# Splitting the resident weights on GpSimd instead of VectorE, with a new interleaving of the attention steps

## The chip, the cores and the metric

The kernel runs on one core of a Trainium2 chip. It is one program of hand-written instruction streams for the five engines: TensorE (PE; its weight loads are shown as PEld), VectorE (DVE), ScalarE (ACT), GpSimd (POOL) and SyncE (SP, which issues most of the DMAs). Each engine works through its stream in order and waits on semaphores. The metric is the device time of one execution in microseconds, lower is better.

## What is computed

One layer with two halves, on 2048 tokens of width 256, all float32:

```python
x = x + _layernorm(attn(_layernorm(x)))
x = x + _layernorm(ffn(_layernorm(x)))

# attn, per token t, 16 heads of 16
h = layernorm(x) * ln1w + ln1b
x_conv = silu(causal depthwise conv of 4 taps over tokens of h)
q, k = l2norm(h @ Wq), l2norm(h @ Wk);  v = _layernorm(h @ Wv, vnw, vnb)      # per head
i_gate, gamma, o_gate = sigmoid(x_conv @ Wig + big), sigmoid(x_conv @ Wg + bg), sigmoid(x_conv @ Wog + bog)
mem[t] = gamma[t] * mem[t-1] + i_gate[t] * k[t] * v[t]                         # a scan over tokens
out = groupnorm(_layernorm(mem) * q) * o_gate
h = x + out @ Wo
h2 = _layernorm(h)
attn = h + silu(h2 @ Wgate) * (h2 @ Wval) @ Wout                               # Wgate, Wval: 256 x 1024

# ffn: 8 experts of width 176, two per token, and a shared one of width 704
routed = sum over the two chosen experts of w * (silu(x @ w_gate) * (x @ w_up)) @ w_down
ffn = routed + sigmoid(x @ shared_gate_w) * (silu(x @ sw_gate) * (x @ sw_up)) @ sw_down
```

## The kernel before

**Tiles and stages.** The 2048 tokens are four blocks b = 0 to 3 of 512 tokens (four tiles of 128). Each block goes through attention, a dense MLP (steps `mup` and `mdn`), routing and the shared expert (`hid` and `sdn`); after the last block the 39 groups of routed tokens follow, and then the final sums. Block 0 has nothing beside it, so its attention part runs in two halves "a" and "b" (`PARTS`), two tiles each. The attention of block b + 1 is woven between the MLP and shared-expert steps of block b.

**Split products.** The MLP, the shared expert, the router and the routed experts multiply float32 numbers as three products of a high and a low part: `hi` is a rounded copy of the weight (format fp32r), `lo = weight - hi`. The weights of the MLP gate and value (`wgt`, `wvl`, 128 x 2 x 1024 each) and of the shared expert (`sup`, 128 x 2 x 1408) stay in SBUF and are split once, in the steps `split:0`, `split:1` and `split:2`. ACT makes the high part (L601, one instruction over both halves c = 0 and 1) and signals `w_hi`. DVE waits for it and makes the low part with one subtraction for each half (L1330), signalling `w_lo`; in `split:0` it also makes the low part of the router's weights (L1333, `wr_lo`). PE waits for the `w_lo` of `wgt` and `wvl` ahead of block 0's first up-product, for that of `sup` ahead of the first `hid`. SP waits for `wr_lo` ahead of the load of the routed experts' weights, since that tile lies over some of the first ones.

**GpSimd.** It prepares constants, then has one step for each tile: `q`, in which three multiplications of 128 x 256 (L566, L567, L568) scale the values and queries by the head norms' weights once ACT has squared the tile (`sq_ready`). Later it issues the indirect DMAs that scatter the tokens. L566 signals `v_scaled`, L568 `q_scaled`.

**DVE in block 0.** After the convolution (L1315, L1320: step `conv`) come the sums of squares of each tile (L1341: `q`), then `rs` (arguments L1348 to L1350, then the reciprocal root of a vector of 64 numbers per partition as eight small instructions L1084 to L1101, each waiting for the one before), `u` (four multiplications and additions on `QKV`, L1364 to L1370), `scan` (L1375, L1381), `var`, `rstd`, `norm`, `affine`, `mean`, `centre`, and so on to the output projection's sum (L1431), the second norm (`ln2`) and `h2`, whose result lets PE begin the MLP.

**What sets the order.** Nothing is scheduled at run time. `FIRST` lists, for each engine, the steps of block 0 and the first ones of block 1 (`+0`) in order. From there on `ORDER` lists the MLP, shared-expert and routing steps, and `PLACE[engine][b - 1]` tells for each of the 45 attention steps of block b ahead of which entry of `ORDER` that engine does it. The data flow is the same on all orders; they differ in what each engine's stream has in front of what.

## Time and profile before

| | |
|---|---|
| median of three runs | 586.29 us (585.4 to 588.57) |
| the profiled execution | 585.4 us, of it the span of the trace 583.7 us |
| busy, share of the span | PE 88%, DVE 69%, ACT 45%, POOL 19% |
| mean granted PE clock | 0.947 of full speed |

The span is what the profile covers; 1.7 us of the execution's time lie around it. All times in the trace count from the span's start. The shares are averages over stages in which different engines are the limit, so they are to be read by stretch: the first 75 us are block 0's attention, from about 79 us the MLP of block 0 runs beside the attention of block 1, and the last 133 us are the routed experts and the final sums.

### The profile page before, as it was taken

The page shows a single profiled execution, that of the slowest core. Times are in us where ns is not written, and L with a number is a line of the kernel's source. Part 1 is how long each engine was busy: PE and PEld are TensorE (multiplying, and loading weights), DVE is VectorE, ACT ScalarE, POOL GpSimd, SP SyncE. Part 2 cuts the span into 40 slices and gives each one's busy share as a digit, 9 for nine tenths or more (in the row PEclk, how much of TensorE's full clock was granted, in tenths as well). Part 3 has the DMA queues.
Part 4 walks back from the last instruction along what each step waited for, and adds up shares of the span by engine and source line. Part 5 has one row for each costly group of instructions (what it writes and reads, how often), then busy time and mean ns, then how long its engine had stood idle before and what let it go on. Part 6 is the DMA issues. An engine that isn't in the chain of part 4 may idle for free.

```text
span 583.7 us, 8060 instructions
## 1 busy us (share of the span) xinstructions
PE 511.3 (88%) x2408; PEld 403.1 (69%) x2408; DVE 402.1 (69%) x1221; ACT 263.1 (45%) x475; POOL 108.1 (19%) x133
## 2 busy tenths in 40 slices
PE   2970597999399999999999997999997899999981
PEld 1540464777276778876687786888876799999871
DVE  6999874699956979954858962516477576767346
ACT  3812665344565332774514147111434466666304
POOL 1510014000014230004050000040023034444300
PEclk9985789999699999999999998999998899999997
DMA  8951000010200020210010101020149134444264
GB/s 286 403 190 36 1 0 0 1 37 1 72 1 1 9 102 0 73 38 0 1 68 5 37 2 36 2 73 0 37 112 294 38 103 129 128 128 121 90 254 144
DMA packets 29548, 44.52 MB, mean 76 GB/s; under 512 B 3083, under 2 KB 24203, under 8 KB 29163
## 3 DMA queue, kind: packets, MB, share of 16 engines
q1 hardware_dynamic: 24515, 33.07, 18.0%
q0 software_dynamic: 3408, 9.38, 4.4%
q10 hardware_dynamic: 1584, 1.57, 0.9%
q8 instruction: 21, 0.34, 0.2%
q14 instruction: 20, 0.16, 0.1%
HBM read 27.67 MB, written 16.34 MB: 75 GB/s over the span
## 4 chain that ended last, share of the span: by engine, by line
PE 67%; DVE 18%; ACT 7%; DMA 4%; issue 3%; POOL 0%; ACTq 0%; POOLq 0%; SPq 0%; DVEq 0%
PE psum L838 14%; PE psum L797 11%; PE psum L799 11%; PE psum L798 11%; PE psum L869 6%; PE psum L807 3%; PE psum L893 3%; DMA RDNR<-rdn 2%; PE psum L889 2%; PE psum L1024 2%; PE psum L1007 1%; PE psum L1054 1%; DVE SM L1446 1%; PE psum L912 1%; DMA YF<-y_routed 1%
## 5 line engine op out<-in xcount | busy, mean ns | idle before, releaser
L702 ACT ACTIVATE SM<-psum 128x512 f32<-128x512 f32 (+1 forms) x56 | 33.1, 594 | 123.6 <-PE psum L799 105.3
L1446 DVE TENSOR_TENSOR SM<-SM,psum 128x512 f32<-128x512 f32 (+1 forms) x56 | 38.2, 682 | 45.6 <-ACT SM L702 45.4
L575 POOL DMA_INDIRECT x_dispatched<-XN,dest x32 | 32.1, 1004 | 156.5 <-DVE XN L1514 148.0
L838 PE MATMUL psum<-WOU,SM 128*128 128x256 f32 x256 | 60.1, 379 | 0.3 <-DVE SM L1446 0.3
L838 PEld LDWEIGHTS psum<-WOU,SM 128*128 128x128 f32 x256 | 48.0, 189 | 9.9 <-issue 2.7
L566 POOL TENSOR_TENSOR QKV<-QKV,hvec 128x256 f32<-128x256 f32 x16 | 12.6, 790 | 214.8 <-ACT IG L644 183.9
L584 POOL DMA_INDIRECT y_routed<-GO,g_dest x39 | 37.9, 971 | 67.7 <-ACT GO L772 67.4
L869 PE MATMUL psum<-WQKV,HT 128*128 128x512 f32 (+1 forms) x128 | 47.0, 516 | 3.6 <-ACT QKV L637 1.8
L838 PE MATMUL psum<-SDN,SM 128*128 128x256 f32 (+1 forms) x192 | 44.6, 381 | 0.0
L869 PEld LDWEIGHTS psum<-WQKV,HT 128*128 128x128 f32 x128 | 25.2, 201 | 24.3 <-issue 19.7
L838 PEld LDWEIGHTS psum<-SDN,SM 128*128 128x128 f32 (+1 forms) x192 | 35.8, 189 | 6.4 <-issue 1.0
L807 PE MATMUL psum<-ident,HN 128*128 128x128 f32 x64 | 13.1, 356 | 21.3 <-DVE HN L1412 16.1
L797 PE MATMUL psum<-H2H,wgtH 128*128 128x512 f32 x64 | 30.8, 481 | 0.0
L797 PE MATMUL psum<-RUPH,GXH 128*128 x78 | 28.9, 371 | 1.9 <-DVE GXL L1528 1.9
L893 PE MATMUL psum<-XC,GW 128*128 128x512 f32 x64 | 28.9, 594 | 0.9 <-ACT QKV L637 0.9
L797 PE MATMUL psum<-XTH,supH 128*128 128x512 f32 x66 | 27.7, 420 | 0.4 <-DVE SM L1446 0.4
L1528 DVE TENSOR_TENSOR GXL<-psum,GXH 128x256 fp32r<-128x256 f32 x39 | 16.5, 424 | 15.9 <-ACT GXH L759 15.9
L807 PEld LDWEIGHTS psum<-ident,HN 128*128 128x128 f32 x64 | 9.1, 177 | 25.0 <-DVE HN L1412 17.0
L799 PE MATMUL psum<-XTH,supL 128*128 128x512 f32 x66 | 26.2, 396 | 0.0
L807 PE MATMUL psum<-ident,QKV 128*128 128x128 f32 x64 | 11.2, 317 | 17.1 <-ACT QKV L615 10.3
L798 PE MATMUL psum<-XTL,supH 128*128 128x512 f32 x66 | 26.0, 394 | 0.0
L799 PE MATMUL psum<-RUPH,GXL 128*128 x78 | 25.6, 328 | 0.0
(302 smaller groups left out, 1319.6 us busy)
## 6 DMA issues: line engine op xcount, KB each, us to landing
XG<-x_dispatched SPq DMA_DIRECT2D x39, 130.0 KB, 2.6
YF<-y_routed SPq DMA_DIRECT2D x4, 1024.0 KB, 9.0
RUPR<-rup SPq DMA_DIRECT2D x1, 2816.0 KB
X<-x SPq DMA_DIRECT2D x4, 512.0 KB, 6.7
x_after_attention<-X SPq DMA_DIRECT2D x4, 512.0 KB, 2.9
QKV<-x ACTq DMA_DIRECT2D x3, 512.0 KB, 3.3
y_shared<-SH SPq DMA_DIRECT2D x3, 512.0 KB, 2.9
SHF<-y_shared SPq DMA_DIRECT2D x1, 1536.0 KB, 19.0
```

What stands on the lines that cost most here:

```text
L575: nc.gpsimd.indirect_dma_start(XD[:, :], bass.IndirectOffsetOnAxis(dest[:, i, old + j:old + j + 1], 0), XN[:, j, :], None).then_inc(dispat ...
L584: nc.gpsimd.indirect_dma_start(YD[:, :], bass.IndirectOffsetOnAxis(g_dest[:, i:i + 1], 0), GO[:, i % ORING, :], None).then_inc(go_kept[i % ...
L702: nc.scalar.activation(SM[0:rows, g % 3, 0:tb], p_pair(n)[0][0:rows, 0:tb], ACT.Silu).then_inc(silu_ready, 1)
L797: nc.tensor.matmul(dst, aH, bH, start=start, stop=False, skip_group_check=shared)
L798: nc.tensor.matmul(dst, aH, bL, start=False, stop=False, skip_group_check=shared)
L799: return nc.tensor.matmul(dst, aL, bH, start=False, stop=stop, skip_group_check=shared)
L807: last = nc.tensor.transpose(dst[:, c, j * P:(j + 1) * P], src(j)[:, c * P:(c + 1) * P], ident[:, :])
L838: last = nc.tensor.matmul(p_down[:, j // 2, (j % 2) * D:(j % 2 + 1) * D], SM[0:rows, g % 3, j * P:(j + 1) * P], weight[0:rows, m, :], star ...
L869: last = nc.tensor.matmul(q_banks(b, m)[:, part, 0:cols.stop - cols.start], HT[:, c, tok], WQKV[:, c, cols], start=c == 0, stop=c == C - 1)
L893: last = nc.tensor.matmul(g_banks(b, m)[:, o, 0:tb], GW[:, c, outs], XC[:, c, 0:tb], start=c == 0, stop=c == C - 1)
L1446: nc.vector.tensor_tensor(SM[0:rows, g % 3, 0:tb], SM[0:rows, g % 3, 0:tb], value_rows(n, rows)[:, 0:tb], ALU.mult).then_inc(hid_ready, 1)
L1528: nc.vector.tensor_tensor(GXL[:, i % 2].rearrange("p c t -> p (c t)"), g_bank(0, i)[:, 0:D], f32(GXH[:, i % 2].rearrange("p c t -> p (c t) ...
```

## The change

The subtraction that makes the low parts of `wgt`, `wvl`, `sup` and of the router's weights leaves DVE's stream and is put into GpSimd's, with the same waits and the same signals. It is the same number of instructions of the same sizes. In GpSimd's `FIRST` the steps `split:0` and `split:1` stand behind `q:3`; `split:2` stands where `ORDER` has it, in the MLP of block 0. ACT keeps the high parts, but both `split:0` and `split:1` now stand behind the gates `g:0` and `g:1` of block 0. Beside that all four tables of `PLACE` and `FIRST` are new.

```diff
--- before.py
+++ after.py
@@ FIRST
     "pe": """
-        ht:0 q:0 q:1 q:2 q:3 g:0 g:1 g:2 ut:0a ut:0b mt:0a mt:0b og:0a og:0b wo:0a wo:0b ht:+0 h2:0a h2:0b""",
+        ht:0 q:0 q:1 q:2 q:3 g:0 g:1 ut:0a mt:0a g:2 ut:0b mt:0b og:0a og:0b wo:0a wo:0b ht:+0 h2:0a h2:0b""",
     "act": """
-        ln0:2 ht:0 split:0 q:0 q:1 xs:0 q:2 q:3 g:0 g:1 mt:0a mt:0b centre:1a centre:1b fetch:+0 g:2 og:0a y0:0a og:0b
-        y0:0b ln0:+2 split:1 ht:+0 ln2:1a ln2:1b h2:0a h2:1a h2:0b h2:1b xs:+0""",
+        ln0:2 ht:0 xs:0 q:0 q:1 q:2 q:3 g:0 g:1 split:0 split:1 mt:0a mt:0b g:2 centre:1a centre:1b fetch:+0 og:0a
+        og:0b y0:0a y0:0b ln0:+2 ln2:1a ht:+0 h2:0a ln2:1b h2:1a h2:0b h2:1b xs:+0""",
     "dve": """
...
-        ln0:0 ln0:1 ln0:2 conv:0 conv:1 conv:2 conv:3 split:0 q:0 q:1 rs:0a rs:1a u:0a u:1a q:2 q:3 rs:0b rs:1b u:2a
-        u:3a u:0b u:1b u:2b u:3b scan:0a scan:1a scan:0b scan:1b var:0a rstd:0a var:0b norm:0a rstd:0b norm:0b
...
+        ln0:0 ln0:1 ln0:2 conv:0 conv:1 conv:2 conv:3 q:0 q:1 rs:0a rs:1a u:0a u:1a u:2a q:2 u:3a q:3 rs:0b rs:1b u:0b
+        scan:0a scan:1a u:1b u:2b u:3b var:0a rstd:0a scan:0b scan:1b norm:0a affine:0a affine:1a var:0b rstd:0b
...
     "pool": """
-        q:0 q:1 q:2 q:3""",
+        q:0 q:1 q:2 q:3 split:0 split:1""",
@@ gpsimd, at()
+                if stage == "split" and b == 0:
+                    k, _ = resident[m]
+                    pool.wait_ge(w_hi, m + 1)
+                    for c in range(C):
+                        nc.gpsimd.tensor_tensor(lo[k][:, c, :], raw[k][:, c, :], f32(hi[k][:, c, :]), ALU.subtract).then_inc(w_lo, 1)
+                    if m == 0:
+                        pool.wait_ge(wr_hi, 1)
+                        nc.gpsimd.tensor_tensor(wrL[:, :, :], wr[:, :, :], f32(wrH[:, :, :]), ALU.subtract).then_inc(wr_lo, 1)
@@ vector, at()
-                if stage == "split" and b == 0:
-                    k, _ = resident[m]
-                    dve.wait_ge(w_hi, m + 1)
-                    for c in range(C):
-                        nc.vector.tensor_tensor(lo[k][:, c, :], raw[k][:, c, :], f32(hi[k][:, c, :]), ALU.subtract).then_inc(w_lo, 1)
-                    if m == 0:
-                        dve.wait_ge(wr_hi, 1)
-                        nc.vector.tensor_tensor(wrL[:, :, :], wr[:, :, :], f32(wrH[:, :, :]), ALU.subtract).then_inc(wr_lo, 1)
```

In the changed kernel the lines between the two places have numbers higher by 8 (L1101 is L1109 there); those behind the second place keep theirs.

GpSimd's stream at the end of block 0's `q` steps, and at the end of block 1's, as a difference between the two kernels:

```order
 L567 TENSOR_TENSOR first_qb<-QKV,hvec 128x256
 L568 TENSOR_TENSOR QKV<-QKV,hvec 128x256
+L573 TENSOR_TENSOR wgtL<-wgtR,wgtH 128x1024 x2
+L576 TENSOR_TENSOR wrL<-wr,wrH 128x256
+L573 TENSOR_TENSOR wvlL<-wvlR,wvlH 128x1024 x2
 L566 TENSOR_TENSOR QKV<-QKV,hvec 128x256
...
+L573 TENSOR_TENSOR supL<-supR,supH 128x1408 x2
```

Five instructions come in behind block 0's last `q`, in one row, and two behind block 1's last one.

DVE's stream from the end of the convolution of block 0 to the first reciprocal root, in the kernel before:

```order
L1320 SCALAR_TENSOR_TENSOR XC<-HT,vec,XC 128x512 x6
L1330 TENSOR_TENSOR wgtL<-wgtR,wgtH 128x1024 x2
L1333 TENSOR_TENSOR wrL<-wr,wrH 128x256
L1341 TENSOR_REDUCE rr<-first_sq 128x48 x2
L1348 TENSOR_SCALAR va<-rr 128x2x16
```

and in the changed one, from the same place, and then the stretch behind the second `rs` of block 0:

```order
L1328 SCALAR_TENSOR_TENSOR XC<-HT,vec,XC 128x512 x6
L1341 TENSOR_REDUCE rr<-first_sq 128x48 x2
L1348 TENSOR_SCALAR va<-rr 128x2x16
...
L1109 SCALAR_TENSOR_TENSOR rr<-rt,rs 128x2x32
L1364 TENSOR_TENSOR QKV<-QKV,rr 128x2x256
L1375 TENSOR_TENSOR IG<-IG,psum 128x256 x2
L1381 SCALAR_TENSOR_TENSOR IG<-GA,carry,IG 128x256 x2
L1384 COPY carry<-IG 128x2
L1366 TENSOR_TENSOR QKV<-QKV,rr 128x2x256
L1368 TENSOR_TENSOR QKV<-QKV,hvec 128x2x256
```

The three subtractions are gone ahead of the sums of squares, and the scan of half a now stands between the first and the second `u` step of half b.

ACT's stream from the first convolution to the mean squares of block 0, in the kernel before:

```order
L601 ACTIVATE wgtH<-wgtR 128x2048
L637 ACTIVATE QKV<-psum 128x768
L644 ACTIVATE first_sq<-QKV 128x768
...
L658 ACTIVATE GA<-psum,vec 128x512 x2
L664 ACTIVATE SH<-psum 128x512 x2
```

and in the changed one:

```order
L656 ACTIVATE XC<-XC 128x512 x2
L645 ACTIVATE QKV<-psum 128x768
L652 ACTIVATE first_sq<-QKV 128x768
...
L666 ACTIVATE GA<-psum,vec 128x512 x2
L609 ACTIVATE wgtH<-wgtR 128x2048
L609 ACTIVATE wvlH<-wvlR 128x2048
L672 ACTIVATE SH<-psum 128x512 x2
```

The high parts of both weights come directly behind the gates, ahead of the mean squares, and the activation of the convolution comes ahead of the first projection's copy.

## Rows read from the trace of the kernel before

**Rows 1.** Busy time of each engine, from the page.

```profile
PE 511.3 (88%) x2408; PEld 403.1 (69%) x2408; DVE 402.1 (69%) x1221; ACT 263.1 (45%) x475; POOL 108.1 (19%) x133
```

**Rows 2.** Busy time by stretch: stretch, length, engines (instructions), PE clock, DMA.

```profile
26.90:60.50 33.60, 14.42 (x49) 8.12 (x47) 31.42 (x84) 8.65 (x14) 4.15 (x5) 0.70 0.36 126
...
116.50:158.00 41.50, 32.64 (x139) 24.75 (x138) 39.00 (x116) 19.68 (x29) 0.00 (x0) 0.90 0.09 28
158.00:400.00 242.00, 237.43 (x1032) 183.46 (x1033) 157.44 (x432) 101.91 (x156) 41.47 (x48) 0.98 0.08 29
```

**Rows 3.** Waits (total, times, longest): to 110 us; 26-75 us; 116-158 us.

```profile
PE psum L807 <- DVE HN L1412: 16.1, 2, 14.8
```

```profile
DVE HR L1431 <- issue: 0.3, 1, 0.3
```

```profile
PE psum L807 <- DVE HR L1431: 5.1, 1, 5.1
```

**Rows 4.** The removed instructions by line: duration ns min/median/max, starts, forms.

```profile
L1330 DVE TENSOR_TENSOR wgtL<-wgtR,wgtH x2: 1218/1218/1218, 17.7 to 18.8; 128x1024 fp32r<-128x1024 f32 x2
L1330 DVE TENSOR_TENSOR wvlL<-wvlR,wvlH x2: 1219/1220/1220, 74.6 to 75.7; 128x1024 fp32r<-128x1024 f32 x2
L1330 DVE TENSOR_TENSOR supL<-supR,supH x2: 1616/1616/1617, 126.2 to 127.8; 128x1408 fp32r<-128x1408 f32 x2
...
L1333 DVE TENSOR_TENSOR wrL<-wr,wrH x1: 949/949/949, 20.0 to 20.0; 128x256 fp32r<-128x256 f32 x1
```

**Rows 5.** DVE timeline, 21 to 36 us: start, duration, instruction, [idle before].

```profile
21.94 0.95 DVE L1341 TENSOR_REDUCE rr<-first_sq 128x48 f32<-128x768 f32 x1 [0.15 <-ACT first_sq L644]
...
23.02 0.71 DVE L1349 TENSOR_SCALAR va<-rr 128x32 f32<-128x32 f32 x1
...
26.92 1.06 DVE L1364 TENSOR_TENSOR QKV<-QKV,rr 128x512 f32<-128x512 f32 x1
28.02 1.10 DVE L1366 TENSOR_TENSOR QKV<-QKV,rr 128x512 f32<-128x512 f32 x1
...
31.16 0.17 DVE L1349 TENSOR_SCALAR va<-rr 128x32 f32<-128x32 f32 x1
...
35.42 0.69 DVE L1366 TENSOR_TENSOR QKV<-QKV,rr 128x512 f32<-128x512 f32 x1
```

**Rows 6.** POOL timeline, 1 to 30 us.

```profile
1.49 0.20 POOL L541 MEMSET centring<- 128x128 f32 x1
...
22.96 0.73 POOL L567 TENSOR_TENSOR first_qb<-QKV,hvec 128x256 f32<-128x256 f32 x1
...
26.71 0.73 POOL L567 TENSOR_TENSOR first_qb<-QKV,hvec 128x256 f32<-128x256 f32 x1
27.52 1.05 POOL L568 TENSOR_TENSOR QKV<-QKV,hvec 128x256 f32<-128x256 f32 x1
28.54 1.18 POOL L566 TENSOR_TENSOR QKV<-QKV,hvec 128x256 f32<-128x256 f32 x1
```

**Rows 7.** DVE and POOL timelines at 85 us, the same instant on both.

```profile
85.20 0.95 DVE L1341 TENSOR_REDUCE rr<-IG 128x48 f32<-128x768 f32 x1 [2.27 <-ACT IG L644]
```

```profile
85.25 0.73 POOL L566 TENSOR_TENSOR QKV<-QKV,hvec 128x256 f32<-128x256 f32 x1 [54.05 <-ACT IG L644]
```

**Rows 8.** ACT timeline around the gates and the mean squares of block 0.

```profile
32.25 0.69 ACT L658 ACTIVATE GA<-psum,vec 128x512 f32<-128x512 f32 x1 [1.03 <-PE psum L889]
41.14 0.60 ACT L664 ACTIVATE SH<-psum 128x512 f32<-128x512 f32 x1 [8.20 <-PE psum L912]
```

**Rows 9.** ACT, then DVE timeline, around the split of `sup`.

```profile
120.46 2.55 ACT L601 ACTIVATE supH<-supR 128x2816 fp32r<-128x2816 f32 x1
```

```profile
123.60 1.22 DVE L1420 TENSOR_TENSOR HN<-HN,OG 128x1024 f32<-128x1024 f32 x1
124.85 1.22 DVE L1389 TENSOR_REDUCE mu<-HN 128x64 f32<-128x1024 f32 x1
```

**Rows 10.** PE timeline, the projections of block 1.

```profile
88.56 2.85 PE L869 MATMUL psum<-WQKV,HT 128*128 128x512 f32 x8 [0.90 <-ACT QKV L637]
```

More of the change, by code:

```diff
@@ L148 @@
     "pe": """
-        ht:0 q:0 q:1 q:2 q:3 g:0 g:1 g:2 ut:0a ut:0b mt:0a mt:0b og:0a og:0b wo:0a wo:0b ht:+0 h2:0a h2:0b""",
+        ht:0 q:0 q:1 q:2 q:3 g:0 g:1 ut:0a mt:0a g:2 ut:0b mt:0b og:0a og:0b wo:0a wo:0b ht:+0 h2:0a h2:0b""",
     "act": """
-        ln0:2 ht:0 split:0 q:0 q:1 xs:0 q:2 q:3 g:0 g:1 mt:0a mt:0b centre:1a centre:1b fetch:+0 g:2 og:0a y0:0a og:0b
-        y0:0b ln0:+2 split:1 ht:+0 ln2:1a ln2:1b h2:0a h2:1a h2:0b h2:1b xs:+0""",
+        ln0:2 ht:0 xs:0 q:0 q:1 q:2 q:3 g:0 g:1 split:0 split:1 mt:0a mt:0b g:2 centre:1a centre:1b fetch:+0 og:0a
+        og:0b y0:0a y0:0b ln0:+2 ln2:1a ht:+0 h2:0a ln2:1b h2:1a h2:0b h2:1b xs:+0""",
     "dve": """
-        ln0:0 ln0:1 ln0:2 conv:0 conv:1 conv:2 conv:3 split:0 q:0 q:1 rs:0a rs:1a u:0a u:1a q:2 q:3 rs:0b rs:1b u:2a
-        u:3a u:0b u:1b u:2b u:3b scan:0a scan:1a scan:0b scan:1b var:0a rstd:0a var:0b norm:0a rstd:0b norm:0b
-        affine:0a affine:0b affine:1a mean:1a affine:1b centre:1a mean:1b centre:1b var:1a var:1b rstd:1a norm:1a
-        rstd:1b norm:1b o:0a ln0:+0 o:0b ln0:+1 wo:0a ln0:+2 ln2:0a wo:0b ln2:1a ln2:0b ln2:1b conv:+0 split:1 h2:1a
-        h2:1b conv:+1 conv:+2 conv:+3""",
+        ln0:0 ln0:1 ln0:2 conv:0 conv:1 conv:2 conv:3 q:0 q:1 rs:0a rs:1a u:0a u:1a u:2a q:2 u:3a q:3 rs:0b rs:1b u:0b
+        scan:0a scan:1a u:1b u:2b u:3b var:0a rstd:0a scan:0b scan:1b norm:0a affine:0a affine:1a var:0b rstd:0b
+        mean:1a norm:0b affine:0b affine:1b mean:1b centre:1a centre:1b var:1a var:1b rstd:1a norm:1a rstd:1b norm:1b
+        o:0a ln0:+0 ln0:+1 wo:0a o:0b ln0:+2 ln2:0a ln2:1a wo:0b ln2:0b ln2:1b conv:+0 conv:+1 conv:+2 conv:+3 h2:1a
+        h2:1b""",
     "pool": """
-        q:0 q:1 q:2 q:3""",
+        q:0 q:1 q:2 q:3 split:0 split:1""",
 }
```

48 rows, old and new, of the table PLACE are left out of this document.

## The prediction, made before the changed kernel was run

> **What bounds the kernel now.** I read the busy shares first [rows 1]: PE has 88%, and DVE's 69% alone would make it look like an engine with room. Then I read the same by stretch, which changes the picture [rows 2]. From 26.9 to 60.5 us DVE is busy for 31.4 of 33.6 us and PE for only 14.4; from 116.5 to 158 us DVE is busy for 39.0 of 41.5 us and PE for 32.6. In both stretches what is left over on DVE is the gap between dependent small instructions, not a wait: from 26 to 75 us the waits list has a single 0.3 us for DVE. From 158 to 400 us it is the other way round, PE is busy for 237.4 of 242 us. The waits [rows 3] say the same from PE's side: its longest one, 14.8 us, is for DVE's normed heads in block 0, and another of 5.1 us is for DVE's `HR` in the second stretch. So there are two DVE-bound stretches, whose length goes straight into the time, and behind each PE takes over. Work taken off DVE pays only in those two, and anything that holds DVE up there costs in full.
>
> **The change, part by part.**
>
> *What leaves DVE in block 0.* Two subtractions of 1.22 us and one of 0.95 us [rows 4] leave the head of DVE's stream. They lie ahead of the first stretch: DVE then sums the squares of tile 1, and it did wait for ACT there, for 0.15 us [rows 5]. ACT's square of tile 1 comes behind PE's second projection, which no step of the change brings forward. So the 3.1 us become idle time of DVE. Gain 0; even the 0.15 us show that the wait is due already. The pair for `wvl` (2.44 us, rows 4) stands at 74.6 us, behind the last `ln2` of block 0, where PE has its block 1 transposes and projection to do before it needs the MLP's input, and the new order puts the rest of the convolution there instead. Gain 0.
>
> *What leaves DVE in the second stretch.* The two subtractions for `sup`, 1.62 us each [rows 4], start at 126.2 us, inside it. They overlap by 0.1 us, so 3.1 us leave a chain that has no idle time: -3.1.
>
> *What the same work costs on GpSimd.* The trace has no GpSimd instruction of this size. Its 128x256 multiplication takes 0.73 us when nothing disturbs it [rows 6]. If all of it scales with the size, 128x1024 takes 2.9 us and 128x1408 4.0 us. If 0.2 us are fixed, as the small memset suggests [rows 6], it is 0.2 + 4 x 0.53 = 2.3 and 0.2 + 5.5 x 0.53 = 3.1 us. I take 2.5 and 3.3. The first block of five is then 4 x 2.5 + 0.73 = 10.7 us (9.9 to 12.3), the pair for `sup` 6.6 us (6.2 to 8.0). The Trainium skill ("GPSIMD Engine Reference", 3.1 Elementwise) has 4.50 us for such an operation at 2048 elements; half of that, an estimate, is 2.25 us for 1024, and the block would be 9.7 us.
>
> *Does that time run beside DVE?* This decides the sign. At 22.96 GpSimd starts a multiplication that ends at 23.69; a DVE instruction on 32 numbers starts at 23.02 and takes 0.71 us, though the same one takes 0.17 us when GpSimd is idle [rows 5, 6]. At 26.92 DVE's multiplication L1364 takes 1.06 us while GpSimd's L567 runs from 26.71 to 27.44: it ends 0.54 us after that. GpSimd's L568 then takes 1.05 us in place of 0.73, ending 0.59 us after DVE's, DVE's L1366 takes 1.10 us in place of 0.69, and GpSimd's L566 1.18. They take turns, one instruction each, and whoever comes second waits until the other's whole instruction has ended. A reduction, which reads one tile, isn't held: L1341 takes 0.95 us beside a running GpSimd multiplication [rows 7], as at 21.94. So while GpSimd works through a row of big instructions that wait for nothing, DVE gets one instruction in between each two of them, unless it is at a reduction. The Trainium skill ("SBUF — State Buffer", SBUF: two separate sides) has this as a port pair that the two share, an exclusive lock for the full instruction, taken by a DVE operation with two SBUF inputs or in a fast mode; the trace agrees, 0.71 against 0.17 us.
>
> *When the first block runs.* ACT's gates end at 32.94 [rows 8]. It then had 8.2 us of idle time, into which the two high parts fit (the `sup` one took 2.55 us for 2816 columns [rows 9], so about 1.9 us each for 2048): no cost on ACT. GpSimd has its first high part at about 34.9 us and the second before it needs it, so its block runs in one row from there, in the middle of the first DVE-bound stretch. DVE is then at the second `rs` of block 0, eight small dependent instructions, or at the `u` and `scan` steps behind it. All of these but L1375 (which reads PSUM) read two tiles or are of the kind of L1349, so each admits one GpSimd instruction ahead of the next. DVE loses the block's 10.7 us less what it can do meanwhile, which is between nothing and L1375 with a reduction, up to 1.5 us. I take 0.7: +10.0 (8.4 to 12.3). Nothing hides it: from here DVE has no wait until 66 us, and PE, ACT and the next block's start hang on it.
>
> *The q steps of GpSimd in block 0.* ACT now makes the convolution's activation first, and its squares of tiles 2 and 3 come up to 1.4 us earlier. GpSimd's multiplications for them move onto DVE's first reciprocal root, small dependent instructions, instead of onto two long ones and two reductions. Against the 0.4 us each that L1364 and L1366 lost, that is 0 to +2; I take +1.
>
> *The second block.* `supH` starts at about the same place on ACT, and GpSimd begins at some 122.5 us in the old time. DVE is at L1420, then at a reduction of 1.22 us [rows 9] and a product from PSUM of 0.7 us, which aren't held, and then at small and two-tile instructions. Of 6.6 us I let DVE cover 1.8: +4.8 (3.0 to 7.2). With the 3.1 us that left DVE: +1.7 (0 to +4).
>
> *The new order.* PE waited three times 0.9 us, one after another, for ACT's copies of block 1's projections [rows 10]. The new table puts an up-product of block 0 between them and takes two or three of these waits away; but the steps behind them, the scan's product most of all, now stand one down-product later. I take -0.8 (0 to -2.7). In block 0 the halves are interleaved otherwise, with the same DVE work, and DVE had no waits to lose. Behind 158 us PE is the bound, and the three products wait for little; the moved steps there are 0, give or take 1.5. SP waits for `wr_lo` some 20 us longer before it loads the routed weights and writes the pads; their first readers come with block 0's routing, far behind it: 0.
>
> *The sum.* 0 + 1.0 + 10.0 + 1.7 - 0.8 = +11.9 us on a span of 583.7, with the 1.7 us around it 597.3 us. The profiled execution took 585.4 us, 0.9 under the median of the three, so against the median it is +11.0 or 1.9%. The unknown costs all low give 0 + 8.4 + 0 - 2.7 = +5.7, 591.1; all high 2 + 12.3 + 4 + 0 = +18.3, 603.7.
>
> **Rivals.** (1) *Faster.* GpSimd works through its long subtractions while DVE isn't held, because the turns seen in the short multiplications don't come with these (another operation, plain rows, another output format). Then only the 3.1 us of `sup` and the 0.8 us of order remain: 585.4 - 3.9 = 581.5. For it: DVE is the bound where that work goes, and GpSimd is idle there. Against it: every overlap of rows 5 and 6. The Trainium skill ("Perfetto Trace Analysis", Optimizing Scalar/DVE Operations) says that with DVE saturated such an offload may make sense, and warns in the same place that the two share a read port. (2) *About half.* The long instruction gives way now and then within itself, and DVE's small ones get through. Half of each block is lost: 5.0 in the first, -3.1 + 2.4 in the second, with +1 and -0.8: +4.5, 590. It decides if GpSimd's durations grow well past 2.9 us while DVE's stay short. (3) *More.* GpSimd's rate for the new format is worse, say 4 us a piece: the blocks are 16.7 and 11, and it is +22, 607. The row that speaks against it is DVE's own, where the fp32r output costs nothing (1.22 us for 1024 columns either way). (4) The moved work is nowhere on the path; only possible together with (1), and it gives 585.
>
> **How the numbers follow.** The forecast, 591.1 to 603.7 with 597 likeliest: 0.74. Rival 1 with 4: 0.10. Rival 2: 0.10. Rival 3: 0.06. The predicted time is 597. The range from 589 to 603.5 leaves out rivals 1 and 3 and a little of 2. A measurement of this kernel can tell about 0.5%, that is below 583.4 and above 589.2. Faster: 0.09, rival 1. Within: 0.06, rival 4 and the low side of 2. Slower: 0.85.
>
> **What would show it.** GpSimd's `wgtL` and `wvlL` instructions at 2.3 to 2.9 us, more where they wait their turn, from 35 to some 47 us. DVE instructions of 0.2 us in that stretch that take 2 to 3 us, as many as there are big GpSimd ones, and none of them reductions. DVE with an idle gap ahead of L1341 at 18 us. PE's long wait for DVE in block 0 longer by about 10 us. In the second stretch two DVE instructions held, for 1.5 to 3.3 us. The rest of the trace shifted by a constant. What would make the prediction wrong: DVE durations in that stretch as before, or GpSimd's block at a place where DVE has reductions or waits.

## The result, and the profile after

The changed kernel takes 606.32 us (605.14 to 609.97, four runs) where the kernel before takes 587.06 us beside it (585.4 to 588.57): the ratio is 1.033, with a 95% interval of 1.028 to 1.038. That is 19.3 us slower. The forecast was 597.0 us in a range of 589 to 603.5. The direction was right, and the size lies outside the range.

The profiled execution of the changed kernel took 609.91 us (span 608.1), 3.6 us over the median. So lengths below are read inside its trace, and totals are taken from the medians.

The page's busy shares, to be held against [rows 1]:

```profile
PE 514.7 (85%) x2408; PEld 405.2 (67%) x2408; DVE 408.8 (67%) x1214; ACT 262.9 (43%) x475; POOL 123.7 (20%) x140
```

DVE lost seven instructions worth 9.1 us [rows 4] and is busy for 6.7 us more. POOL gained seven and 15.6 us. Busy time here includes the time in which an instruction is held.

Busy time by stretch of the changed kernel, with the columns of [rows 2]:

```profile
29.40:76.00 46.60, 14.14 (x45) 7.90 (x44) 40.63 (x88) 9.80 (x13) 9.93 (x5) 0.66 0.30 99
130.00:175.00 45.00, 33.13 (x136) 25.22 (x135) 39.99 (x102) 19.29 (x28) 7.28 (x2) 0.87 0.07 24
175.00:420.00 245.00, 237.57 (x1031) 182.46 (x1029) 155.56 (x441) 103.11 (x158) 41.24 (x48) 0.98 0.08 29
```

The first stretch has grown from 33.6 to 46.6 us with the same PE work. DVE now stands still or waits in it for 6.0 us, not 2.2. The PE-bound stretch behind has hardly changed.

GpSimd's timeline, the new instructions (start, length of the group, instruction, count, idle time before):

```profile
34.79 4.65 POOL L573 TENSOR_TENSOR wgtL<-wgtR,wgtH 128x1024 fp32r<-128x1024 f32 x2 [5.45 <-ACT wgtH L609]
39.39 0.72 POOL L576 TENSOR_TENSOR wrL<-wr,wrH 128x256 fp32r<-128x256 f32 x1
40.08 4.64 POOL L573 TENSOR_TENSOR wvlL<-wvlR,wvlH 128x1024 fp32r<-128x1024 f32 x2
136.41 7.28 POOL L573 TENSOR_TENSOR supL<-supR,supH 128x1408 fp32r<-128x1408 f32 x2 [23.04 <-ACT supH L609]
```

The first three rows follow one another from 34.8 us. The four long instructions in them take 2.32 us each, so the block is 9.9 us long, where 10.7 was forecast. The Trainium skill ("GPSIMD Engine Reference", 3.1 Elementwise) gives 4.50 us for twice the columns. Half of that, an estimate, is 2.25 us each, and the trace agrees within 0.07 us.

DVE's timeline beside them:

```profile
34.62 0.23 DVE L1097 TENSOR_TENSOR rt<-rs 128x64 f32<-128x64 f32 x1
34.88 2.34 DVE L1098 SCALAR_TENSOR_TENSOR rt<-rt,va 128x64 f32<-128x64 f32 x1
37.25 2.27 DVE L1099 SCALAR_TENSOR_TENSOR rt<-rt 128x64 f32<-128x64 f32 x1
39.55 0.65 DVE L1100 SCALAR_TENSOR_TENSOR rs<-rt,rs 128x64 f32<-128x64 f32 x1
40.23 2.26 DVE L1107 TENSOR_TENSOR rt<-rs 128x64 f32<-128x64 f32 x1
42.53 2.27 DVE L1108 SCALAR_TENSOR_TENSOR rt<-rt,va 128x64 f32<-128x64 f32 x1
44.83 0.23 DVE L1109 SCALAR_TENSOR_TENSOR rr<-rt,rs 128x64 f32<-128x64 f32 x1
...
50.72 0.69 DVE L1396 TENSOR_REDUCE va<-SH 128x32 f32<-128x512 f32 x1 [0.55 <-ACT SH L672]
...
56.11 0.75 DVE L1375 TENSOR_TENSOR IG<-IG,psum 128x256 f32<-128x256 f32 x2 [2.69 <-PE psum L815]
```

This is the picture that the prediction drew: one DVE instruction gets in for each GpSimd instruction, and five steps of 0.23 us take 9.8 us together, 8.6 lost. The last row was not in it. DVE waits for 2.69 us for a PE product, in a stretch in which it "had no waits to lose". The reason stands in PE's timeline:

```profile
47.98 2.07 PE L920 MATMUL psum<-centring,IG 128*128 128x128 f32 x8 [14.16 <-DVE IG L1381]
49.84 5.72 PE L901 MATMUL psum<-XC,GW 128*128 128x512 f32 x8
55.40 0.60 PE L815 MATMUL psum<-ident,QKV 128*128 128x128 f32 x4
```

The product for the output gate (L901, step `g:2`), which stood ahead of the transposes before, now stands between the two halves of `ut`. DVE's second scan needs the transposes behind it (L815). The product also finds a slower clock: it takes 5.72 us at a granted clock of 0.62 (between the levels of 1.2 and 2.4 GHz), soon after 14.2 us in which PE was idle. In the kernel before it ran straight behind other products, in 3.60 us at a clock of 1.00:

```profile
32.05 3.60 PE L893 MATMUL psum<-XC,GW 128*128 128x512 f32 x8
```

The second stretch, DVE's timeline:

```profile
136.43 4.24 DVE L1418 TENSOR_TENSOR HN<-HN,QKV 128x1024 f32<-128x1024 f32 x1
140.71 4.06 DVE L1420 TENSOR_TENSOR HN<-HN,OG 128x1024 f32<-128x1024 f32 x1
```

Two instructions of 1.23 and 1.22 us are held, 5.85 us in all.

How far the trace lags behind that of before, at the same instruction: +2.5 us at the last step of the first reciprocal root (L1109, seven of whose eight steps are held by GpSimd's `q` multiplications and take 0.65 to 0.80 us, where two were before), +14.3 at block 0's first gated product (L1425, 75.46 against 61.11), +15.0 at block 1's reduction L1396, +16.9 at its L1393, +19.1 at its L1453 (160.76 against 141.68), and +21.8 at block 3's L1453 (420.35 against 398.55). At the end of the span it is +24.4. The two traces are of executions that took 3.6 us over and 1.7 us under their medians of 606.32 and 587.06, so that the +19.1 at L1453 comes this near to the 19.3 us of the medians is in part chance, and what is lost behind it was not traced to a row.

### The profile page after: what moved, and what is told of

Same layout as the page of the kernel before. It is cut to its first block, busy times and chain, and to the rows that moved or that the text cites. A ratio compares the mean times of both kernels' runs of the same rounds, so it can differ in the third digit from the quotient of the medians.

```text
span 608.1 us, 8061 instructions
## 1 busy us (share of the span) xinstructions
PE 514.7 (85%) x2408; PEld 405.2 (67%) x2408; DVE 408.8 (67%) x1214; ACT 262.9 (43%) x475; POOL 123.7 (20%) x140
## 4 chain that ended last, share of the span: by engine, by line
PE 62%; DVE 24%; ACT 6%; issue 4%; DMA 2%; POOL 0%; ACTq 0%; DVEq 0%; POOLq 0%; SPq 0%
PE psum L846 12%; PE psum L805 10%; PE psum L806 10%; PE psum L807 10%; PE psum L877 6%; PE psum L936 2%; PE psum L815 2%; PE psum L901 2%; PE psum L1032 1%; PE psum L1015 1%; PE psum L920 1%; DVE SM L1446 1%; PE psum L1062 1%; PE psum L897 1%; DVE HN L1418 1%
## 5 line engine op out<-in xcount | busy, mean ns | idle before, releaser
L1446 DVE TENSOR_TENSOR SM<-SM,psum 128x512 f32<-128x512 f32 (+1 forms) x56 | 38.2, 683 | 51.3 <-ACT SM L710 51.1
L877 PE MATMUL psum<-WQKV,HT 128*128 128x512 f32 (+1 forms) x128 | 45.5, 504 | 4.2 <-ACT QKV L645 2.5
L805 PE MATMUL psum<-H2H,wgtH 128*128 128x512 f32 x64 | 31.6, 493 | 0.0
L901 PE MATMUL psum<-XC,GW 128*128 128x512 f32 x64 | 31.0, 629 | 0.0
L815 PE MATMUL psum<-ident,HN 128*128 128x128 f32 x64 | 10.9, 315 | 20.0 <-DVE HN L1412 15.0
L1528 DVE TENSOR_TENSOR GXL<-psum,GXH 128x256 fp32r<-128x256 f32 x39 | 16.5, 424 | 16.2 <-ACT GXH L767 15.8
L806 PE MATMUL psum<-H2L,wgtH 128*128 128x512 f32 x64 | 26.0, 407 | 0.0
L807 PE MATMUL psum<-H2H,wgtL 128*128 128x512 f32 x64 | 26.0, 406 | 0.0
L806 PE MATMUL psum<-RUPL,GXH 128*128 x78 | 25.7, 329 | 0.0
## 6 DMA issues: line engine op xcount, KB each, us to landing
SHF<-y_shared SPq DMA_DIRECT2D x1, 1536.0 KB, 19.5
```

Of the source, the lines that this page charges most:

```text
L805: nc.tensor.matmul(dst, aH, bH, start=start, stop=False, skip_group_check=shared)
L806: nc.tensor.matmul(dst, aH, bL, start=False, stop=False, skip_group_check=shared)
L807: return nc.tensor.matmul(dst, aL, bH, start=False, stop=stop, skip_group_check=shared)
L815: last = nc.tensor.transpose(dst[:, c, j * P:(j + 1) * P], src(j)[:, c * P:(c + 1) * P], ident[:, :])
L877: last = nc.tensor.matmul(q_banks(b, m)[:, part, 0:cols.stop - cols.start], HT[:, c, tok], WQKV[:, c, cols], start=c == 0, stop=c == C - 1)
L901: last = nc.tensor.matmul(g_banks(b, m)[:, o, 0:tb], GW[:, c, outs], XC[:, c, 0:tb], start=c == 0, stop=c == C - 1)
```

## The experiments

Each is compared with runs of the kernel before on the same chip. These had medians of 586.35 (E1 to E4), 587.48 (E5 to E8), 587.9 (E9 to E12) and 587.58 us (E13 to E15). So ratios are compared across groups. They are worked out from the single executions and differ a little from the quotient of the medians. A lag at an instruction is against the trace of the kernel before from which the rows ahead of the prediction come.

**E1, the old order with the subtractions on GpSimd.** The tables of before; `split:0` and `split:1` stand behind GpSimd's `q:3`.

```diff
@@ after.py, PLACE and FIRST: as before, but
     "pool": """
-        q:0 q:1 q:2 q:3""",
+        q:0 q:1 q:2 q:3 split:0 split:1""",
```

> The tables of the kernel before, with only the low parts moved to GpSimd (split:0 and split:1 behind q:3 there, split:2 where ORDER has it). My theory, that a GpSimd instruction with SBUF inputs and a DVE instruction with two SBUF inputs or of the small TENSOR_SCALAR kind never run together, so that DVE loses GpSimd's time: the wgt block (two of 2.3 us and one of 0.7) holds DVE from 31 us for some 4.8 us, wvl holds it for 2 us at 71 us, sup costs 5.9 on DVE and saves 3.1; together +9 to +10 on the kernel before, 595 to 597. The rival, that the new order is what costs: no change or 3 us faster, 583 to 587.

Measured: 597.96 us, ratio 1.018 (1.014 to 1.022), 1 us above the expected range. GpSimd's hold is real without the new order, and costs more than half of the 19 us. From the timelines of E1, GpSimd and then DVE:

```profile
32.33 4.65 POOL L573 TENSOR_TENSOR wgtL<-wgtR,wgtH 128x1024 fp32r<-128x1024 f32 x2
...
132.18 7.32 POOL L573 TENSOR_TENSOR supL<-supR,supH 128x1408 fp32r<-128x1408 f32 x2 [23.89 <-ACT supH L609]
```

```profile
32.46 2.30 DVE L1097 TENSOR_TENSOR rt<-rs 128x64 f32<-128x64 f32 x1
34.79 2.27 DVE L1098 SCALAR_TENSOR_TENSOR rt<-rt,va 128x64 f32<-128x64 f32 x1
...
132.69 3.77 DVE L1420 TENSOR_TENSOR HN<-HN,OG 128x1024 f32<-128x1024 f32 x1
136.49 1.22 DVE L1389 TENSOR_REDUCE mu<-HN 128x64 f32<-128x1024 f32 x1
137.74 1.81 DVE L1390 TENSOR_SCALAR mu<-mu 128x64 f32<-128x64 f32 x1
```

The lag is +5.3 us behind the second reciprocal root, +8.9 at block 0's last H2L (the `wvl` pair comes later here and costs 3.6 to 3.7) and +10.2 at L1453. At `sup` 4.2 us are held (3.77 for 1.23, 1.81 for 0.19) and the lag grows by 1.1. The reduction between them keeps its 1.22 us beside GpSimd's work, as in [rows 7].

**E2, the new order with the subtractions on DVE.**

```diff
@@ after.py, split in DVE's at() and not in GpSimd's; FIRST
     "dve": """
-        ... u:3b var:0a ... conv:+3 h2:1a
+        ... u:3b split:0 var:0a ... conv:+3 split:1 h2:1a
```

> The new tables with the low parts back on DVE: split:0 behind u:3b, split:1 behind the convolution of block 1, split:2 where ORDER has it. My theory: GpSimd's first block costs 8.5 us less, sup 2.8 us less, and split:0 on DVE (3.1 us) falls largely into the 3.2 us that DVE waits for PE there: 594 to 598, so 8 to 12 us faster than the changed kernel but still 8 to 10 slower than before, which is then the cost of the order. The rival, that the order costs nothing and GpSimd all: 585 to 588. The rival, that the order is all: 604 to 606.

Measured: 594.78 us, ratio 1.014 (1.011 to 1.016), as expected. The new order is no gain even where GpSimd has nothing of it: with the subtractions on DVE it costs 7.9 us (1.35% of 587). The first two subtractions stand at other places than before, but in part in idle time: the wait for PE ahead of the second scan is 0.73 us here, and 2.28 us in E9, where they are left out. E9 asks for the order's price without them.

**E3, GpSimd's subtractions in pieces of 256 columns, new order.**

```diff
-        W_UP, W_SHARED = 2 * C, 3 * C
+        W_UP, W_SHARED = 2 * C * 4, 2 * C * 4 + C * 6
...
                     for c in range(C):
-                        nc.gpsimd.tensor_tensor(lo[k][:, c, :], raw[k][:, c, :], f32(hi[k][:, c, :]), ALU.subtract).then_inc(w_lo, 1)
+                        wide = shapes[k][2]
+                        for n0 in range(0, wide, 256):
+                            part_cols = slice(n0, min(n0 + 256, wide))
+                            ins = nc.gpsimd.tensor_tensor(lo[k][:, c, part_cols], raw[k][:, c, part_cols],
+                                                          f32(hi[k][:, c, part_cols]), ALU.subtract)
+                            ins.then_inc(w_lo, 1)
```

> The changed kernel with each GpSimd subtraction cut into pieces of 256 columns (4 for wgt and wvl, 6 for sup, in each half). If a running GpSimd instruction is waited for as a whole: DVE's stretched instructions take at most 0.8 us in place of 2.3 and 4.2, but there are four times as many, and the block costs about what it did: 604 to 608. If DVE lost time to shared bandwidth or to the length of the instruction itself, DVE would run almost free between pieces: 596 to 600.

Measured: 597.15 us, ratio 1.018 (1.015 to 1.020). My expectation missed: 9 us come back. From the timelines of E3, GpSimd and then DVE:

```profile
35.08 5.95 POOL L576 TENSOR_TENSOR wgtL<-wgtR,wgtH 128x256 fp32r<-128x256 f32 x8 [5.46 <-ACT wgtH L614]
...
42.07 7.30 POOL L576 TENSOR_TENSOR wvlL<-wvlR,wvlH 128x256 fp32r<-128x256 f32 x8
```

```profile
35.12 0.77 DVE L1104 SCALAR_TENSOR_TENSOR rt<-rt 128x64 f32<-128x64 f32 x1
35.92 0.65 DVE L1105 SCALAR_TENSOR_TENSOR rs<-rt,rs 128x64 f32<-128x64 f32 x1
...
43.82 1.10 DVE L1373 TENSOR_TENSOR QKV<-QKV,hvec 128x512 f32<-128x512 f32 x1
```

A DVE instruction now loses 0.4 to 0.55 us (0.65 and 0.77 for 0.22 or 0.23, 1.10 for 0.69), whatever its own length, and not 2.04. At each turn DVE waits for what is left of one GpSimd instruction, and that is now a short one. DVE's long instructions in turn keep GpSimd waiting: the two rows of eight take 13.3 us where the four whole ones took 9.3. So in the same time DVE gets far more done.

**E4, the changed kernel with the output gate's product put back.**

```diff
@@ after.py FIRST
     "pe": """
-        ht:0 q:0 q:1 q:2 q:3 g:0 g:1 ut:0a mt:0a g:2 ut:0b mt:0b og:0a ...
+        ht:0 q:0 q:1 q:2 q:3 g:0 g:1 g:2 ut:0a mt:0a ut:0b mt:0b og:0a ...
```

> The changed kernel with PE's g:2 of block 0 back in front of ut:0a, as before, and nothing else. My reading of the trace: the 2.7 us that DVE waits for PE's ut:0b go away, since g:2 then runs while DVE is held by GpSimd: 602.5 to 604, 2.5 to 3.5 faster than the changed kernel. If the wait comes from the late mt:0a instead, it moves and nothing is gained: 605 to 607.

Measured: 605.24 us, ratio 1.030 (1.025 to 1.035). In its trace DVE's wait of 2.69 us is gone, and the lag at L1453 is +16.3 in place of +19.1. But against the changed kernel's ratio of 1.033 (1.028 to 1.038) the intervals overlap, and the median lies in the rival's range of 605 to 607, so with GpSimd holding DVE this run is inconclusive. E13 asks the same without GpSimd.

**E5 and E6, which list costs.** E5 has the new order with the subtractions on DVE and `split:0` ahead of `q:0` in DVE's list. E6 has the same list for block 0, and the old table for everything later.

```diff
@@ E2's FIRST
     "dve": """
-        ln0:0 ln0:1 ln0:2 conv:0 conv:1 conv:2 conv:3 q:0 ... u:3b split:0 var:0a ...
+        ln0:0 ln0:1 ln0:2 conv:0 conv:1 conv:2 conv:3 split:0 q:0 ... u:3b var:0a ...
```

> New order with all subtractions on DVE, as in the run of 594.8 us, but the first of them (3.3 us of DVE) back in front of the q steps, where the trace has DVE idle for 4 us (2.43 and 1.64 us at 20 and 22 us). What is left beside the kernel before is the order alone. Theory (the new order costs time by itself, the place of the first subtraction only adds to it): 591 to 592 us, so 5 us over the kernel before. Rival (the order is harmless, the 594.8 us came from where the subtractions stood): 586 to 588 us.

> Of the new order only the list for the first 80 us (with the first subtraction in front of the q steps, all on DVE); the table for what comes later is the old one. With new order everywhere the trace was 5.3 us behind at the end of block 0, 3.3 us of which the subtraction accounts for, and lost another 3 us between 142 and 207 us. Theory (two places, one in each table): 588.5 to 589.5 us. Rival (all of the order's cost is in the first list): 591 to 592 us. Other rival (none of it there): 586 to 587 us.

Measured: 609.16 and 609.04 us, ratios 1.037 (1.033 to 1.041) and 1.036 (1.032 to 1.040). Both failed as experiments, by my own edit. DVE's timeline in E5:

```profile
34.67 2.36 DVE L1330 TENSOR_TENSOR wgtL<-wgtR,wgtH 128x1024 fp32r<-128x1024 f32 x2 [16.89 <-ACT wgtH L601]
```

The low part needs the high part, and ACT's list still had `split:0` behind the gates. DVE waited 16.9 us for it. E6 shows the same wait, 17.92 us. They show only that a step can't be moved on one engine alone; the rivals are not told apart by them.

**E7, only the later table.** The list for block 0 of before, with its subtractions on DVE, and the new `PLACE`.

```diff
@@ before.py: FIRST as before, PLACE of after.py
```

> The counterpart: old list for the first 80 us, new table for all that comes later, subtractions on DVE where the old lists have them. Theory (two places): 589 to 590 us, with the loss between 142 and 207 us in the trace (first late product of block 2's input norm at 210 us instead of 207.3). Rival (all of it in the first list): 586 to 587 us.

Measured: 595.63 us, ratio 1.014 (1.011 to 1.018). It is more than I expected, and it lies elsewhere. PE's timeline in E7:

```profile
85.05 5.49 PE L869 MATMUL psum<-WQKV,HT 128*128 128x512 f32 x8 [4.01 <-ACT QKV L637]
```

Block 1's second projection stands ahead of the first up-products and waits 4.0 us for ACT, where the kernel before did up-products in that time. The lag jumps from +0.7 to +6.3 us at block 1's fourth sum of squares, and goes to about +10.5 by 217 us. The same rows behind the new list for block 0 don't cost as much: in E9 below, this product waits 0.96 us.

**E8, the kernel before with `sup` in idle time.** ACT's high part and DVE's subtractions move from 120 and 126 us to places where both engines waited.

```diff
@@ before.py steps()
-        yield *step, 0
+        yield from [(*s, 0) for s in ([step] if step != ("split", 0, 2) else []) + ([("split", 0, 2)] if n == 3 else [])]
```

> Kernel before with nothing changed but the place of the third subtraction (sup, 3.15 us of DVE at 126.2 us) and of its rounding on ACT: DVE does it behind the third product SM at 113.8 us, where it stood idle for 2.72 us ahead of the reduction of IG, and ACT rounds sup at 109 us, where it stood idle for 4.8 us. Theory (DVE sets the end from 117 to 142 us, so what leaves that stretch for idle time is gained): 3.1 saved, 0.45 given back ahead of the reduction, so 583.3 to 584 us. Rival (the stretch is set by PE or by ACT's half of it, and the gain is waited away by 163 us): 586 to 586.6 us.

Measured: 587.52 us, ratio 1.000 (0.998 to 1.002). Nothing is gained. DVE's timeline in E8, three of its five waits between L1393 and L1453 (the other two are of 0.43 and 0.30 us ahead of L1446):

```profile
128.84 1.41 DVE L1121 BATCH_NORM_STATS2 hst<-QKV 128x6 f32<-128x256 f32 x4 [0.21 <-DMA QKV<-x]
...
131.86 1.22 DVE L1396 TENSOR_REDUCE va<-IG 128x64 f32<-128x1024 f32 x1 [0.79 <-ACT IG L668]
...
140.71 1.36 DVE L1425 TENSOR_TENSOR OG<-OG,GA 128x512 f32<-128x512 f32 x2 [0.61 <-ACT GA L673]
```

Ahead of the old place of `sup` this trace lags 0.6 us. At L1393 DVE is 2.5 us ahead, and at L1453 it lags 0.3 us again. None of the five waits was there before; they sum to 2.3 us, four of them for ACT, whose `SM`, `GA` and `OG` steps in turn wait for PE. PE's products come no earlier, as a row of PE's timeline shows, first of the kernel before, then of E8:

```profile
139.39 1.89 PE L838 MATMUL psum<-WOU,SM 128*128 128x256 f32 x8
```

```profile
139.70 1.89 PE L838 MATMUL psum<-WOU,SM 128*128 128x256 f32 x8
```

PE is busy for 31.3 of the 31.8 us from 110 to 141.8 us in the kernel before, and for 31.6 in E8. So up to there PE's stream, with ACT behind it, is a second chain as long as DVE's, and in this order the 3.1 us were not to be had.

**E9, the changed kernel without GpSimd's work.** The subtractions are cut to 8 columns of each row. PE reads the high parts where it read the low ones, so the output leaves out the low parts and counts a product with the high ones twice.

```diff
@@ after.py, gpsimd
-                        nc.gpsimd.tensor_tensor(lo[k][:, c, :], raw[k][:, c, :], f32(hi[k][:, c, :]), ALU.subtract).then_inc(w_lo, 1)
+                        nc.gpsimd.tensor_tensor(lo[k][:, c, 0:8], raw[k][:, c, 0:8], f32(hi[k][:, c, 0:8]), ALU.subtract).then_inc(w_lo, 1)
@@ the same for wrL; tensor, up_product: weight(None, lo, c) and weight(half, lo, c) read hi; route: wrL reads wrH
```

> The changed kernel with its order as it is, but GpSimd's subtractions cut to 8 columns of each row, and PE reading the high parts where it read the low ones (so the low parts' contribution is left out of the output; PE's instructions are as many and as long). What is left is the new order and DVE without the subtractions. Theory (the order costs the 8 us by itself, GpSimd's hold on DVE the rest): 594 to 595.5 us. Rival (the order costs nothing unless GpSimd holds DVE at the same time, and the 594.8 us with all on DVE came from where its subtractions stood): 584 to 587 us. Middle case (only the 3.3 us of the first subtraction came from its place): 591 to 592 us.

Measured: 592.38 us, ratio 1.008 (1.005 to 1.011). This is the price of the order with the subtractions on no engine: +4.7 us (0.8% of 587; 4.5 by the medians), nearest to the middle case of what I had written. It is less than E2's 7.9, and the account below says where the difference lies. DVE's timeline in E9, then PE's:

```profile
46.76 0.75 DVE L1375 TENSOR_TENSOR IG<-IG,psum 128x256 f32<-128x256 f32 x2 [2.28 <-PE psum L815]
...
96.92 0.95 DVE L1341 TENSOR_REDUCE rr<-IG 128x48 f32<-128x768 f32 x1 [4.42 <-ACT IG L652]
102.29 0.95 DVE L1341 TENSOR_REDUCE rr<-GA 128x48 f32<-128x768 f32 x1 [3.82 <-ACT GA L652]
```

```profile
40.90 5.31 PE L901 MATMUL psum<-XC,GW 128*128 128x512 f32 x8
```

The wait for PE in block 0 is there without any GpSimd work, and in block 1 the last two sums of squares wait 4.42 and 3.82 us, where both waited 2.79 before. E13 shows that most of this second loss is given back by L1453.

**E10, the old order without GpSimd's work.** E1 with the same cut as E9.

```diff
@@ E1, gpsimd and tensor: the cuts and the reads of E9
```

> Old order, the subtractions on GpSimd as in the run of 598.0 us, cut to 8 columns in the same way (low parts left out of the output). It shows what DVE gains when the three subtractions leave it and nothing holds it. Theory (the first filled idle time, the second is waited away behind ACT's products, and the third, by the run that moved it into idle time, is waited away before 142 us): 585.5 to 587 us. Rival (the 3.1 us of sup or the 2.4 us of wvl are gained): 581.5 to 584 us.

Measured: 587.91 us, ratio 1.001 (0.998 to 1.003). When the subtractions leave DVE in the old order and nothing holds it, the time stays. DVE again waits at the places of E8, 1.01 us ahead of L1396 and 0.61 us ahead of L1425.

**E11, copies in place of subtractions.** E1 with GpSimd copying the raw tile instead, so that the low parts are wrong.

```diff
-                        nc.gpsimd.tensor_tensor(lo[k][:, c, :], raw[k][:, c, :], f32(hi[k][:, c, :]), ALU.subtract).then_inc(w_lo, 1)
+                        nc.gpsimd.tensor_copy(lo[k][:, c, :], raw[k][:, c, :]).then_inc(w_lo, 1)
```

> As the run of 598.0 us (old order, low parts on GpSimd), with GpSimd's subtractions replaced by copies of the same tiles (one input instead of two; the low parts are then wrong, so that the output is not the reference's). Theory (any GpSimd instruction over these tiles keeps DVE out for its whole length): the copies are as long as the subtractions or somewhat shorter, and the time is 593 to 598 us. Rival (it is the second input that does it): DVE's small steps at 32 to 40 us keep their 0.23 us beside a copy, 586 to 587 us.

Measured: 591.77 us, ratio 1.006 (1.003 to 1.008), between the two expectations. GpSimd's timeline in E11, then DVE's:

```profile
31.47 2.02 POOL L573 CAST wgtL<-wgtR 128x1024 fp32r<-128x1024 f32 x2
```

```profile
31.61 0.97 DVE L1097 TENSOR_TENSOR rt<-rs 128x64 f32<-128x64 f32 x1
32.62 0.94 DVE L1098 SCALAR_TENSOR_TENSOR rt<-rt,va 128x64 f32<-128x64 f32 x1
```

The mechanism is the theory's: a copy holds DVE for its whole length too. Only the length is another, 1.04 us and not 2.32.

**E12, the later table for blocks 2 and 3 alone.**

```diff
@@ before.py, PLACE: for each engine the first row (block 1) as before, the second and third of after.py
```

> Kernel before (subtractions on DVE) with the rows of the new table for blocks 2 and 3 alone; the rows for block 1 and the list for block 0 are the old ones. With the whole new table the time was 595.6 us, 6.3 us of it lost between 86 and 103 us (PE's second QKV product of block 1 stands in front of the up products and waits 4.0 us for ACT), and 3 us between 149 and 217 us. Theory (the two losses are independent): 589 to 590 us. Rival (the second loss only comes where block 1 was reordered): 586 to 587.5 us.

Measured: 588.44 us, ratio 1.002 (1.000 to 1.004), between the two expectations. The rows for blocks 2 and 3 cost about 1 us in the old order, at most 2.3 by the interval; most of the price lies in block 0's list and block 1's row.

**E13, E9 with the output gate's product put back.** The edit of E4.

```diff
@@ E9 FIRST
     "pe": """
-        ht:0 q:0 q:1 q:2 q:3 g:0 g:1 ut:0a mt:0a g:2 ut:0b mt:0b og:0a ...
+        ht:0 q:0 q:1 q:2 q:3 g:0 g:1 g:2 ut:0a mt:0a ut:0b mt:0b og:0a ...
```

> The new order without GpSimd's work (low parts left out of the output, 592.4 us), with one step put back: PE's product for the output gate, 5.3 us at 40.9 us of that trace, stands again in front of the transposes, and no longer between the two halves of the second scan, where DVE waited 2.28 us for it. Theory (that wait is one of the two losses of the order): 589.5 to 590.5 us. Rival (the 2.3 us are given back later, since block 1's loss is waited for by PE and ACT anyway): 592 to 593 us.

Measured: 589.2 us, ratio 1.003 (1.001 to 1.005). PE's timeline in E13:

```profile
31.71 3.60 PE L901 MATMUL psum<-XC,GW 128*128 128x512 f32 x8
```

The product is back at 3.60 us and at a granted clock of 1.00, DVE's wait of 2.28 us ahead of the second scan is gone, and the lag at L1453 falls from +4.2 to +0.4. One step of one list thus makes up about 3 of the 4.7 us (with both intervals, 0.6 to 5.3). Block 1's loss is still in this trace, +2.5 us at its L1396, but only 0.4 of it is left at L1453.

**E14, also block 1's start put back.** E13, with the two first up-products ahead of block 1's second projection on PE, and `h2:1` ahead of the last convolution steps on DVE.

```diff
@@ E13
     "pe": [
-        [0, 0, 1, 2, 3, ...
+        [0, 2, 2, 2, 3, ...
     "dve": """
-        ... conv:+0 conv:+1 conv:+2 conv:+3 h2:1a h2:1b
+        ... conv:+0 h2:1a h2:1b conv:+1 conv:+2 conv:+3
```

> As the run before it, and the steps of block 1's start put back too: on PE the two first up products of block 0 stand in front of block 1's second QKV product, and on DVE the low halves of the up products' input (H2L, which the up products wait for) in front of the last six steps of the convolution. Theory (the order's cost is the gate product plus this place): 587.5 to 589 us, about the kernel before. Rival (the cost is spread over many small moves, or lies in what comes after 140 us): 590 us or more.

Measured: 589.77 us, ratio 1.004 (1.003 to 1.006). This is nearer to the rival: it buys nothing, and DVE's waits at the four sums of squares only move (4.70, 2.80, 2.20 in place of 2.80, 4.43, 3.83). What E13 leaves of the order's price, 1.6 us, isn't located.

**E15, the old order in pieces of 256 columns.** E1 with the edit of E3.

```diff
@@ E1, gpsimd: the loop over pieces of E3
```

> Old order with the subtractions on GpSimd (598.0 us in whole rows), in pieces of 256 columns. In the new order pieces took 9 us off. Theory (a DVE step is kept out for the rest of the GpSimd instruction that runs as it begins, so many short ones let DVE's steps through in between): 591 to 594 us. Rival (the old order lets DVE pay only its 10 us of port time, in whatever pieces it comes): 597 to 599 us.

Measured: 593.41 us, ratio 1.011 (1.008 to 1.015), as expected: by the ratios 3.8 us less than E1. GpSimd's timeline in E15, then DVE's:

```profile
30.77 5.51 POOL L576 TENSOR_TENSOR wgtL<-wgtR,wgtH 128x256 fp32r<-128x256 f32 x8
```

```profile
30.89 0.68 DVE L1102 TENSOR_TENSOR rt<-rs 128x64 f32<-128x64 f32 x1
...
35.60 1.23 DVE L1373 TENSOR_TENSOR QKV<-QKV,hvec 128x512 f32<-128x512 f32 x1
```

None of these versions beats the kernel before. In its order the subtractions stand on DVE where they cost nothing that can be measured (E8, E10).

**The account.** The ratios to the kernel before:

| subtractions | on DVE | left out | on GpSimd, whole rows | on GpSimd, in pieces |
|---|---|---|---|---|
| old order | 1 (kernel before) | 1.001 (E10) | 1.018 (E1) | 1.011 (E15) |
| new order | 1.014 (E2) | 1.008 (E9) | 1.033 (changed kernel) | 1.018 (E3) |

GpSimd's hold costs 1.75% or 10.3 us in the old order, and 2.5% or 14.8 us in the new one. The order costs 0.75% or 4.4 us with the subtractions left out, and 1.35% or 7.9 us with them on DVE. What leaving DVE is worth hangs on the order too: nothing in the old one, 0.55% or 3.2 us in the new one (with both intervals, 0.8 to 5.6). That order and hold add up to 4.5 us more than their sum is only just clear of the noise: the four intervals together are 4.3 us wide to each side.

The traces show a place for it. These are the busy times, with the columns of [rows 2], of the stretch from block 1's L1396 to its L1453, first in the old order (kernel before, E10, E1), then in the new one (E2, E9, changed kernel):

```profile
116.50:141.68 25.18, 24.79 (x107) 19.07 (x106) 24.02 (x54) 11.82 (x14) 0.00 (x0) 1.00 0.07 22
116.12:141.27 25.15, 24.75 (x107) 19.18 (x106) 21.40 (x53) 11.71 (x14) 0.36 (x2) 1.00 0.07 22
125.59:151.85 26.26, 24.97 (x107) 19.08 (x106) 25.10 (x52) 11.82 (x14) 7.32 (x2) 1.00 0.06 21
123.10:148.70 25.60, 23.47 (x101) 17.97 (x100) 23.79 (x55) 13.08 (x17) 0.00 (x0) 1.00 0.06 21
122.76:145.86 23.10, 23.03 (x100) 17.69 (x98) 20.93 (x53) 13.03 (x16) 1.34 (x2) 1.00 0.08 24
131.54:160.76 29.22, 24.94 (x100) 18.80 (x98) 26.75 (x52) 13.03 (x16) 7.28 (x2) 0.94 0.06 19
```

In the old order PE has 24.8 us of work in a stretch of 25.2. When the 3.1 us of `sup` leave DVE the length stays, so DVE has about that much to spare; E1 holds it for 4.2 us, and the stretch grows by only 1.1. The new order has less of PE's work between the two points, 23.0 to 23.5 us (24.9 in the changed kernel, at a granted clock of 0.94). There the stretch shrinks by 2.5 us when `sup` leaves DVE, and then nothing is spare: 5.85 us are held, and it grows by 6.1. What the hold costs behind L1453 wasn't traced.

## Why the prediction was right and wrong

- *DVE-bound stretches.* Right for the first one and for delays. As a reading of the kernel before it is wrong for gains in the second: 39.0 busy of 41.5 us [rows 2] was read as "a chain that has no idle time: -3.1". E8 and E10 took the 3.1 us out of that order and got nothing, since up to 141 us PE was full as well. The row's 32.6 us of PE is a mean over 41.5 us, whose idle part lies behind 141 us. A busy share tells that DVE is full, not that nothing else is. In the new order the term came near all the same: from E2 to E9 the stretch is 2.5 us shorter and the whole 3.2 us. That is luck: by the rows of the account it comes from PE's having less work in the stretch in the new order, of which the prediction says nothing.
- *What leaves DVE in block 0: 0.* Right in the old order. The 3.1 us became a wait of DVE for ACT ahead of L1341 at 20 to 22 us (2.27 and 0.91 us in the changed kernel), and E10 shows no gain from the `wvl` pair either.
- *GpSimd's durations*, 2.5 and 3.3 us: 2.32, and for `sup` 3.64 with its turn. Rival 3 wanted 4 us a piece.
- *Turns, one whole instruction each.* Right. The four DVE steps of 2.3 us stood where they were looked for, one for each of the four subtractions of 1024 columns, and in E1 the reduction kept its length. Held steps speak against rival 1, and rival 2 wanted DVE's small steps to stay short. The Trainium skill ("SBUF — State Buffer", SBUF: two separate sides) calls it an exclusive lock for the whole instruction; with steps of 0.23 us that take 2.27, the trace agrees.
- *First block +10.0:* 8.6 measured, within 8.4 to 12.3.
- *The q steps +1:* +1.7 in the changed kernel's trace, the 2.5 us of lag at the first root less the 0.8 that L1364 and L1366 no longer lose.
- *Second block +4.8 - 3.1 = +1.7:* from L1396 to L1453 the stretch grew by 1.1 in the old order and by 4.0 in the new one. The hold alone is +6.1 there, between 3.0 and 7.2 but above the 4.8, since the reduction that was to give DVE cover stood behind L1420 and an `SM` product, too late.
- *The new order -0.8 (0 to -2.7).* This is the step that failed. Instead of -0.8 us the order costs 7.9 with the subtractions on DVE (E2) and 4.4 to 4.7 with them left out (E9). The sentence behind it was "in block 0 ... DVE had no waits to lose". It had next to none to lose, but it could get one: the move of `g:2` on PE, printed in the diff, puts a 3.60 us product in front of transposes that DVE needs, and PE's clock makes it 5.3 to 5.7 us. E13 gives 3 us of it back. In block 1, which was to gain "two or three" waits of 0.9 us, the projections are further apart: the last two sums of squares wait 8.2 us together and not 5.6; by L1453 this is nearly made up again (E13). What is left of the price isn't located. The bounds of the term held no loss at all, though it covered four new tables.
- *The sum.* Put next to the ratios, in the order before, E2, E9, changed kernel, the forecast was -0.8 for the order, -3.1 for what leaves DVE and 1.0 + 10.0 + 4.8 = +15.8 for the hold. Measured are +7.9, -3.2 and +14.8, which is +19.5 and not +11.9. So the order's term makes up the whole miss and a little more. By the other way through the table, over E10 and E1, they are about 0 for what leaves DVE, +10.3 for the hold and +8.9 for the order, and its term is again the one that is far off. Without it the forecast was +12.7 us, and E1 took +11.6 by the medians; that this fits so well is in part luck, since in E1 the `wvl` pair ran at 76 us and the `q` steps hardly moved. Rival 3 came near the time (607) for a reason that is refuted.
